# GpSimd's queue issues the stores of a binary convolution block, in place of ScalarE's

**Profile.** How to read it: one execution, slowest core, us unless ns; L and a number is a source line. 1 busy time by engine, 2 the same in 40 slices (tenths; PEclk the granted TensorE clock), 3 DMA queues, 4 the chain that set the end, 5 groups by cost and what they waited for, 6 DMA issues and landing times. The chain is left out here.

```text
span 534.9 us, 6874 instructions
## 1 busy us (share of the span) xinstructions
PE 453.1 (85%) x2560; PEld 250.3 (47%) x2560; DVE 493.9 (92%) x388; ACT 425.7 (80%) x228; POOL 1.3 (0%) x9
## 2 busy tenths in 40 slices
PE   0677998888888998888889988888899888888691
PEld 0333555444544554455445555445555544554340
DVE  5257899999999999999999999999999999999984
ACT  2356798888898888888988888889988888887644
POOL 0000000000000000000000000000000000000000
PEclk9977999999999999999999999999999999999897
DMA  8939989999999999999999999999999999988875
GB/s 293 432 125 337 345 313 431 356 392 425 422 427 419 421 423 406 424 431 418 429 424 419 418 422 414 427 428 424 426 426 415 424 431 429 416 313 329 289 302 223
DMA packets 24279, 206.79 MB, mean 387 GB/s; under 512 B 3280, under 2 KB 3280, under 8 KB 12240
## 3 DMA queue, kind: packets, MB, share of 16 engines
q1 hardware_dynamic: 12208, 103.95, 49.0%
q10 hardware_dynamic: 12064, 102.77, 45.6%
HBM read 103.95 MB, written 102.76 MB: 386 GB/s over the span
## 5 line engine op out<-in xcount | busy, mean ns | idle before, releaser
L417 PE MATMUL conv<-packed,signs 128*128 128x392 f16 x2304 | 419.8, 339 | 65.1 <-DVE main L308 43.9
L417 PEld LDWEIGHTS conv<-packed,signs 128*128 128x128 f16 x2304 | 225.8, 99 | 248.4 <-issue 84.9
L534 ACT ACTIVATE main<-main,t 128x3136 f32<-128x3136 f32 (+1 forms) x34 | 93.7, 2755 | 59.3 <-DVE main L315 59.3
L315 DVE TENSOR_SCALAR main<-main,t 128x3136 f32<-128x3136 f32 (+1 forms) x66 | 122.6, 1858 | 0.3
L308 DVE SCALAR_TENSOR_TENSOR main<-conv,t,main 128x1568 f32<-128x1568 f32 x64 | 118.1, 1845 | 4.6 <-PE conv L427 4.6
L300 DVE SCALAR_TENSOR_TENSOR main<-low_conv,t,main 128x1568 f32<-128x1568 f16 x64 | 117.9, 1843 | 2.4 <-ACT low_conv L474 2.4
L474 ACT ACTIVATE low_conv<-conv 128x1568 f16<-128x1568 f32 x64 | 93.9, 1467 | 22.1 <-PE conv L417 18.1
L515 ACT ACTIVATE high<-main,t 128x3136 f32<-128x3136 f32 x32 | 92.7, 2896 | 9.8 <-DVE main L315 9.8
L293 DVE TENSOR_TENSOR packed<-upper,lower 128x1680 f16<-128x1680 f16 x64 | 66.0, 1031 | 17.0 <-PE conv L417 14.0
L484 ACT ACTIVATE upper<-main,t 128x1624 f16<-128x1624 f32 x32 | 52.7, 1648 | 11.7 <-DMA main<-x 9.7
L427 PE MATMUL conv<-low_conv,unpack 128*128 128x392 f16 x256 | 52.8, 328 | 6.3 <-ACT low_conv L474 6.3
(11 more groups left out here) (34 smaller groups left out, 5.8 us busy)
## 6 DMA issues: line engine op xcount, KB each, us to landing
main<-x SPq DMA_DIRECT2D x32, 1568.0 KB, 12.4
out<-main ACTq DMA_DIRECT2D x30, 1568.0 KB, 12.7
pass<-x SPq DMA_DIRECT2D x32, 784.0 KB, 15.6
main<-x SPq DMA_DIRECT2D x32, 784.0 KB, 8.0
out<-high ACTq DMA_DIRECT2D x32, 784.0 KB, 9.7
out<-pass ACTq DMA_DIRECT2D x32, 784.0 KB, 8.3
out<-main ACTq DMA_DIRECT2D x4, 784.0 KB, 3.3
main<-w SPq DMA_DIRECT2D x2, 576.0 KB, 6.9
```

The costliest lines, as they stand in the source:

```text
L315: nc.vector.tensor_scalar(part, part, high[:, k:k + 1], low[:, k:k + 1], ALU.min, ALU.max).then_inc(clipped[k], 1)
L417: ins = nc.tensor.matmul(conv[b][:, chunk * BANK:chunk * BANK + CHUNK], signs[k][:, tap * P:(tap + 1) * P], window[:, :, 0:SIDE], start=(t ...
L534: nc.scalar.activation(done, done, ACT.Identity, bias=clip_bias[:, 1:2]).then_inc(out_final, 1)
```

**Starting point.**

- time, median of 3 runs (lowest to highest): 537.24 us (533.65 to 537.52)
- the profiled execution's own time: 536.71 us
- its span: 534.9 us
- VectorE busy: 493.9 us (92%)
- TensorE (matmul) busy: 453.1 us (85%)
- ScalarE busy: 425.7 us (80%)
- GpSimd busy: 1.3 us
- HBM traffic: 206.7 MB, 386 GB/s over the span
- stores: 98, all issued by ScalarE's queue

**Task.**

```python
def bconv3x3(x, w):                       # binarize: 1.0 where >= 0, else -1.0
    return conv(binarize(x), binarize(w), padding=1)

x_act, x_idle = (x[:, :P], x[:, P:])      # P = 128
out = hardtanh(bn(bconv3x3(x_act, w1), ...1) + x_act)
x_idle = x_idle + move0_bias
out = channel_shuffle(concatenate([out, x_idle], axis=1))
x_act2, x_idle2 = (out[:, :P], out[:, P:])
out = hardtanh(bn(bconv3x3(x_act2, w2), ...2) + x_act2)
x_idle2 = x_idle2 + move1_bias
out = channel_shuffle(concatenate([out, x_idle2], axis=1))
```

**Patch.** The three store helpers move from ScalarE's program to GpSimd's, where a loop over the images, written out in full, waits for the same semaphores and issues the stores. ScalarE's program keeps its activations and loses the waits that stood before each store.

```diff
 # ScalarE
-            def store_out(n, slot, row, count): ...
-            def store_high(n, slot): ...
-            def store_pass(n, slot): ...
                 if leaving is not None:
-                    act_engine.wait_ge(moved, leaving + 1)
-                    store_high(leaving, high_slot(it, c - 1)[0])
                     slot, turn = pass_slot(it, c - 1)
 ...
-                        if in_halves(last):
-                            act_engine.wait_ge(out_final, ended(last, part))
-                            store_out(last, main_slot(it, c - 3)[0], (1 - part) * HROWS, HROWS)
                 if before is not None and not is_last(before):
                     round_low(1, before, reused=last is not None)
-                if leaving is not None:
-                    act_engine.wait_ge(pass_added, leaving + 1)
-                    store_pass(leaving, pass_slot(it, c - 1)[0])
-                if last is not None and not in_halves(last):
-                    act_engine.wait_ge(out_final, ended(last))
-                    store_out(last, main_slot(it, c - 3)[0], 0, SIDE)
 # GpSimd
+            def store_out(n, slot, row, count):
+                pixels = slice(row * SIDE, (row + count) * SIDE)
+                dst = out[n:n + 1, :, :, pixels].rearrange("o i (a z) q -> (o i a) z q", z=2)[:, 0, :]
+                pool.dma_start(dst, main[slot][:, pixels]).then_inc(main_out[slot], 16)
+
+            def store_high(n, slot):
+                dst = out[n:n + 1, :, 1, :].rearrange("o i q -> (o i) q")
+                pool.dma_start(dst, high_tile[slot][1::2, :]).then_inc(high_out[slot], 16)
+
+            def store_pass(n, slot):
+                dst = out[n:n + 1, :, 3, :].rearrange("o i (h q) -> (o i) h q", h=2)
+                pool.dma_start(dst, pass_tile[slot][:, :]).then_inc(pass_out[slot], 16)
+
+            for c in range(1, IMAGES + 3):
+                leaving, last = c - 1, c - 3
+                if leaving < IMAGES:
+                    pool.wait_ge(moved, leaving + 1)
+                    store_high(leaving, leaving % HIGH_SLOTS)
+                    pool.wait_ge(pass_added, leaving + 1)
+                    store_pass(leaving, leaving % PASS_SLOTS)
+                if last >= 0 and in_halves(last):
+                    pool.wait_ge(out_final, ended(last))
+                    store_out(last, last % MAIN_SLOTS, HROWS, HROWS)
+                    pool.wait_ge(out_final, ended(last, 1))
+                    store_out(last, last % MAIN_SLOTS, 0, HROWS)
+                elif last >= 0:
+                    pool.wait_ge(out_final, ended(last))
+                    store_out(last, last % MAIN_SLOTS, 0, SIDE)
```

More of the change, by code:

```diff
@@ L487, in take_signs @@
                                      bias=tiny, scale=LARGE).then_inc(lower_signs, 1)
[L489 to L500, removed]
             act_engine.wait_ge(s_chain, 1)
```

**Predicted.** VectorE, at 99.24 of 100 us, and the DMA engines, at a share of 1.01, were taken as full. 537.2 us plus 1 for the last store and 2 for disturbance gave 540 us, between 533 and 560.

**Effect.** New time over old: 1.0107, so slower.

Timed together, the kernel before took 536.46 us and the changed one 541.52 us (medians of 4 runs each; 540.72 to 543.78 after). The ratio is 1.0107, with a 95% interval of 1.0066 to 1.0147: slower by about 1%, some 5 to 6 us. Every ratio here is estimated over all runs in the fast state, so it is not exactly the quotient of the two medians beside it.

A forecast was written before the change was run, and what follows sets the result against it.

The forecast's parts named there:

- ScalarE gains nothing from losing the issues: ScalarE's queue: three issues fewer per image; its compute does not wait for them, the gain goes into the clip wait; 0 us.
- Stores that move forward free nothing: Full stretch: GpSimd issues the `pass` store some 5 us sooner, but nobody waits for what it frees; 0 us.
- The last store costs 1 us more in the open: Behind the last clip: GpSimd's own cost of an issue, priced by no row, stands in the open; 1 us allowed.
- 2 us of disturbance in the full stretch: Full stretch: held-up VectorE instructions or slightly worse transfers, 0.06 us in each of 32 images; 2 us.
- The sum, 540 us in a range of 533 to 560: Whole kernel: 537.2 + 1 + 2 = 540 us, between 533 and 560.
- The likeliest case: Whole kernel: time within 1% of before, chance 0.48.
- The strongest way to clearly slower: VectorE's clip and sign instructions held up while GpSimd prepares stores: 22 us, 559 in all; slower by over 1%: 0.44.
- the 0.58 us that were reckoned for each issue: GpSimd's issues: ScalarE's 0.58 us per issue, taken over 98 stores and VectorE's 39% share for the 22 us.

**Why the prediction was near in its time and wrong in where the time comes from.**

**The main cause.** The changed kernel is slower because at its end all engines wait for GpSimd's drain, the record with which an engine finishes when the program's block closes. GpSimd's lasts until 5.1 us behind the landing of the last store (540.24 against 535.17 us), where the kernel before was done 0.5 us behind its last landing. SyncE's wait for the others at the close went from 0.2 to 5.0 us, 4.8 of the 5.6 us by which the span grew. With the last four stores back on ScalarE, and 94 still on GpSimd, that wait is 0.2 us again and the kernel took 1.0033 (0.9996 to 1.0070) of the time before, against 1.0107 (1.0066 to 1.0147) for the change. The drain grows with the traffic that went through GpSimd's queue: it outlasts that queue's last packet by 0.44 us after one store, 1.79 after 34, 5.43 after 98, and 7.06 with 96 small loads on top. Whether all of the program's traffic counts, or only that of the last images, these runs do not tell.

The Trainium skill, DMA: Bandwidth & Descriptors, section "SWDGE vs HWDGE vs iDMA", says that for a DMA issued by GpSimd software computes the descriptors and appends them to rings in SBUF. The profile agrees as far as it goes: the 102.77 MB of stores moved from a queue of the kind hardware_dynamic to one of the kind software_dynamic, in the same 12,064 packets (before, then after):

```profile
q10 hardware_dynamic: 12064, 102.77, 45.6%
q0 software_dynamic: 12064, 102.77, 45.0%
```

That winding up these rings is what the drain spends its 5 us on is a guess that no run shows.

**The steps, one by one.**

- *ScalarE gains nothing from losing the issues: 0 us.* Right. Its wait for VectorE's clip grew instead, from 59.3 us in total to 64.8, and VectorE stayed at 99.2 to 99.5 of every 100 us.
- *Stores that move forward free nothing: 0 us.* Right. The issue of `pass` starts 0.3 us behind its activation instead of 4.9, and an image still takes 15.2 us in the full stretch.
- *The last store costs 1 us more in the open.* This is the step that failed. For the store alone it was fair: it lands 0.74 us later, 0.55 of them gained since the last activation began. But the step followed the work only to the landing, and the end of the program is where every engine has drained. In the profiled executions the term was 5.6 us, not 1: 0.74 to the landing and 4.8 behind it. The profile before had no sign of it, as GpSimd's drain took 0.42 us at 1.8 us into the program; a reader could have asked what a queue that had carried nothing would do at the close once it carried all stores.
- *2 us of disturbance in the full stretch.* Mis-sized: about 0. An image takes 15.2 us before and after, the clip's mean went from 1,858 to 1,860 ns, and the 5.6 us at the end are all that the span grew by. With 94 of the 98 issues still on GpSimd and only the last four back on ScalarE, the ratio of 1.0033 reaches down to 0.9996; up to 0.7% of something else is not excluded.
- *The sum, 540 us in a range of 533 to 560.* The measured 541.52 us lies close to it, but by luck of the terms: 2 us that were not there stood in for a part of the 4.8 us that were missed. The likeliest case was put within 1% (0.48) and the outcome, 1.0107, lies on that border, with an interval that reaches to both sides of it.
- *The strongest way to clearly slower: GpSimd holds up VectorE's one-input instructions, 22 us.* It did not come; the wait fell on the other side. A store of `pass` that GpSimd began inside a clip took 1.72 us instead of the 0.62 it takes near the end with VectorE's clip not running, and its issue ended 0.12 us behind the clip. Where the clip was the later one, it grew by about 0.1 us at most, and not by the 0.58 us that were reckoned for each issue. The Trainium skill, SBUF — State Buffer, section "A bandwidth-pool intuition that's wrong (but worth ruling out)", says that a DMA issued by GpSimd beside a VectorE copy that holds the port both share waits for its descriptors until VectorE's end and about 115 ns more; the trace agrees, with 0.12 us. In this kernel's order the clip starts first and the store of `pass` behind it in 29 of 32 images, and 28 of these issues were long (1.53 to 1.96 us). So the wait falls on an engine that is busy for 16% of the span.

**What to carry to other kernels.**

Follow a change to the place where all engines meet, not only to the last landing. The same 98 stores left ScalarE with a drain of 0.15 us and GpSimd with one of 8.63 us, and GpSimd's stands in the open if it issues the last transfer. When GpSimd's queue is to carry much of the traffic, issue its last transfer well ahead of the end and give the final ones to another queue: here, with GpSimd's last issue at 511.8 us and its drain over at 521.9 of 533.8 us, that took the wait at the close from 5.0 back to 0.2 us. And where a wait at the close names an engine that has long been done, look at the durations of all the drains.

**What the runs showed of the hardware that was not expected.**

- GpSimd's drain waits for its own transfers and then goes on for a time that grows with what its queue has carried: 0.44 us behind 144 packets, 1.79 behind 4,896, 5.43 behind 12,064, 7.06 behind 15,136. It repeats to 0.01 us in the two runs of the changed kernel (5.43 and 5.43).
- ScalarE's drain did not wait for its transfers: with all 98 stores on its queue it was over at 531.70 us, 2.7 us ahead of the last landing at 534.43.
- The same 98 stores in the same 12,064 packets moved as well from GpSimd's queue as from ScalarE's: 421 to 422 GB/s in the full stretch, against 421 to 423.
- Where an issue by GpSimd was already under way when a clip of VectorE started, the clip was a little longer, though far from the whole of the issue. A half clip that started 0.14 us into an issue of 0.53 us took 1.17 us in place of 1.10, in both runs of the changed kernel, with the 34 stores of `main` alone on GpSimd, and with the 96 small loads. In that last run a full clip 0.20 us into an issue of 0.61 took 2.00 us in place of 1.91, and one 0.23 us into an issue of 0.57 took 1.93. An instruction that takes signs, 0.33 us into an issue of 0.55, kept its 1.06 us. The changed kernel, at 525.64 us:

```profile
525.50 0.53 POOL L542 DMA_DIRECT2D out<-main  x1 [5.00 <-ACT main L519]
525.64 1.17 DVE L315 TENSOR_SCALAR main<-main,t 128x1568 f32<-128x1568 f32 x1
...
528.60 1.10 DVE L315 TENSOR_SCALAR main<-main,t 128x1568 f32<-128x1568 f32 x1
```
